# Routed experts: register-addressed weight loads, scattered slot results and a six-plane read in a two-layer transformer kernel

### Which function is being tuned?

```python
x = x + L0_xattn(layernorm(x), ctx)      # 1024 tokens x 256, 16 heads of 128
x = x + L0_ffn(layernorm(x))             # routed experts: the change is around this
x = x + L1_xattn(layernorm(x), ctx)
x = x + L1_ffn(layernorm(x))             # 7 routed and 1 shared expert
...
def L0_ffn(x):                           # E, M = 28, 176;  TOP_K = 6
    scores = softmax(x @ gate_weight.T)
    topk_w, topk_idx = top_k(scores, 6)
    topk_w = topk_w / topk_w.sum(-1, keepdims=True)
    cw = zeros((T, 28)).at[arange(T)[:, None], topk_idx].add(topk_w)
    for e in range(28):
        h = silu(x @ w_gate[e]) * (x @ w_up[e])
        y = y + cw[:, e, None] * (h @ w_down[e])
    return y
```

### What was edited?

Expert weights: SyncE reads the expert number of a slot into a register and issues two plain loads (gate/up, and down with 88 partitions). Token rows are gathered with 28 more columns that hold the routing weights; VectorE picks the slot's weight and ScalarE applies it when it copies the result. GpSimd scatters each result into one of six planes in token order. Attention 1 reads the six planes of a tile with one plain load, and VectorE sums them. One-hot matrices are built with one instruction per tile and kind on VectorE, and scaled on ScalarE.

```diff
-WROW = CH * PAIR + 2 * DIM
+XROW = DIM + E0
+TOK = TILES * P
+WB, XB, YBUF = 4, 3, 4
...
-        def gather_w(s_):
-
-            eng = nc.gpsimd
-            wait(eng, M0s["y_done"], s_ - WB + 1)
-            eng.indirect_dma_start(out=w_slot[s_ % WB], out_offset=None, in_=d["w0"],
-                                   in_offset=bass.IndirectOffsetOnAxis(ap=w_row[:, s_:s_ + 1], axis=0)).then_inc(w_in[s_ % WB], 16)
-
         def gather_x(s_):
 
             eng = nc.gpsimd
             wait(eng, M0s["x_tr"], s_ - XB + 1)
+            wait(eng, M0s["w_mul"], s_ - XB + 1)
             eng.indirect_dma_start(out=x_slot[s_ % XB], out_offset=None, in_=xs_d[:, :],
                                    in_offset=bass.IndirectOffsetOnAxis(ap=x_row[:, s_:s_ + 1], axis=0)).then_inc(x_in0[s_ % XB], 16)
 
+        def scatter_y(s_):
 
             eng = nc.gpsimd
+            eng.wait_ge(M0s["y_cp"], s_ + 1)
+            if s_ == 0:
+                eng.wait_ge(M0s["x_row"], 2)
+            eng.indirect_dma_start(out=yt_d[:, :], out_offset=bass.IndirectOffsetOnAxis(ap=y_row[:, s_:s_ + 1], axis=0),
+                                   in_=y_f[s_ % YBUF], in_offset=None).then_inc(y_out[s_ % YBUF], 16)
...
         def m0_pool():
 
             S, eng = M0s, nc.gpsimd
-            eng.wait_ge(S["w_row"], 1)
-            for s_ in range(WB):
-                gather_w(s_)
             eng.wait_ge(S["x_row"], 1)
             eng.wait_ge(S["xs_out"], 16 * TILES)
-            for s_ in range(WB + 1):
+            eng.wait_ge(S["cw_out"], 16)
+            for s_ in range(XB):
                 gather_x(s_)
-            for s_ in range(WB, SLOTS):
-                gather_w(s_)
-                if s_ + 1 < SLOTS:
-                    gather_x(s_ + 1)
+            for s_ in range(SLOTS):
+                scatter_y(s_)
+                if s_ + XB < SLOTS:
+                    gather_x(s_ + XB)
...
             def take_y(s_):
                 eng.wait_ge(S["y_done"], s_ + 1)
                 wait(eng, y_out[s_ % YBUF], 16 * (s_ // YBUF))
-                nc.scalar.copy(y_f[s_ % YBUF], ps[:, Y0B[s_ % 2], 0:DIM]).then_inc(S["y_cp"], 1)
+                eng.wait_ge(S["w_sum"], s_ + 1)
+                nc.scalar.activation(y_f[s_ % YBUF], ps[:, Y0B[s_ % 2], 0:DIM], ACT.Copy,
+                                     scale=w_sum[:, s_ % 2:s_ % 2 + 1]).then_inc(S["y_cp"], 1)
...
             for t in range(TILES):
+                hot_values(eng, t)
                 wait(eng, S["ids"], t - 1)
-                for k in range(TOP0):
-                    nc.vector.tensor_scalar(hotP[t % 2][:, k, :], row0, place_of[:, t, k:k + 1], None, ALU.is_equal)
-                    last = nc.vector.tensor_scalar(hotS[t % 2][:, k, :], row0[:, 0:SLOTS2], slot_of[:, t, k:k + 1],
-                                                   tokid[:, t:t + 1], ALU.is_equal, ALU.mult)
-                last.then_inc(S["hot"], 1)
+                nc.vector.tensor_tensor(hotS[t % 2], rowb[:, 0:SLOTS2].unsqueeze(1).to_broadcast([P, TOP0, SLOTS2]),
+                                        slot_of[:, t, :].unsqueeze(2).to_broadcast([P, TOP0, SLOTS2]),
+                                        ALU.is_equal).then_inc(S["hot_s"], 1)
...
+            def weigh(s_):
+                eng.wait_ge(x_in0[s_ % XB], 16 * (s_ // XB + 1))
+                if s_ == 0:
+                    eng.wait_ge(S["e_row"], 2)
+                wait(eng, S["w_sum"], s_)
+                nc.vector.scalar_tensor_tensor(w_mul, row0[:, 0:E0], e_all[:, s_:s_ + 1], x_slot[s_ % XB][:, DIM:XROW],
+                                               ALU.is_equal, ALU.mult).then_inc(S["w_mul"], 1)
+                eng.wait_ge(S["w_mul"], s_ + 1)
+                wait(eng, S["y_cp"], s_ - 1)
+                nc.vector.tensor_reduce(w_sum[:, s_ % 2:s_ % 2 + 1], w_mul, AX.X, ALU.add).then_inc(S["w_sum"], 1)
...
             for s_ in range(SLOTS):
-                sp.wait_ge(M0s["y_cp"], s_ + 1)
-                sp.dma_start(ys_d[s_ * P:(s_ + 1) * P, :], y_f[s_ % YBUF]).then_inc(y_out[s_ % YBUF], 16)
+                e_ = sp.value_load(e_row[0:1, s_:s_ + 1], min_val=0, max_val=E0 - 1)
+                wait(sp, M0s["y_done"], s_ - WB + 1)
+                sp.dma_start(gu_w[s_ % WB], d["gu"][bass.ds(e_, 1)].rearrange("e p (c n) -> p (e c) n", c=CH)).then_inc(
+                    w_in[s_ % WB], 16)
+                sp.dma_start(dn_w[s_ % WB][0:HALFM], d["wd"][bass.ds(e_, 1)].rearrange("e (c p) n -> p (e c) n", c=2)).then_inc(
+                    w_in[s_ % WB], 16)
...
+            for i in range(YBUF):
+                sp.wait_ge(y_out[i], 16 * len(range(i, SLOTS, YBUF)))
+            for t in range(TILES):
+                wait(sp, L2["sum"], t - 1)
+                sp.dma_start(got[t % 2], yt_d[0:TOP0 * TOK, :].rearrange("(k t p) n -> t p k n", t=TILES, p=P)[t]).then_inc(
+                    got_in[t % 2], 16)
```

More of the change, by code:

```diff
@@ L76, in program @@
         R = sb("R", [P, 29696], F32R)
-        F = sb("F", [P, 15872])
+        F = sb("F", [P, 14976])
         ps = ctx.enter_context(nc.psum_tensor("ps", [P, 8, 512], FP32))
-        xs_d = nc.dram_tensor("xs", (TILES * P, DIM), FP32, kind="Internal").ap()
-        ys_d = nc.dram_tensor("ys", (SLOTS * P, DIM), FP32, kind="Internal").ap()
+        xs_d = nc.dram_tensor("xs", (TILES * P, XROW), FP32, kind="Internal").ap()
+        yt_d = nc.dram_tensor("yt", (TOP0 * TOK + YBUF * P, DIM), FP32, kind="Internal").ap()
         class Cut:
@@ L132, in program @@
         m = Cut(R, tail_r)
-        hotP = [m.take(TOP0, P) for _ in range(2)]
+        hotV = [m.take(TOP0, P) for _ in range(2)]
         hotS = [m.take(TOP0, SLOTS2) for _ in range(2)]
@@ L165, in program @@
         w = Cut(F, slot_at[0])
[L166 to L170, removed]
+        gu_w, dn_w = [w.take(CH, PAIR) for _ in range(WB)], [w.take(2, DIM) for _ in range(WB)]
+        x_slot = [w.take(XROW) for _ in range(XB)]
         xT_f = [w.take(CH, P) for _ in range(2)]
+        sg_at = w.at
         sg_f, h_f = [w.take(M0) for _ in range(2)], [w.take(M0) for _ in range(2)]
@@ L174, in program @@
         y_f = [w.take(DIM) for _ in range(YBUF)]
-        same_f = w.take(TILES * TOP0 * E0).rearrange("p (t k e) -> p t k e", t=TILES, k=TOP0)
+        ids = w.take(3, SLOTS)
+        hot_f = [sb(f"hot{i}", [P, TOP0, P], BF16) for i in range(2)]
+        slot_end = w
         w = Cut(F, slot_at[0])
-        got = [[w.take(DIM) for _ in range(TOP0)] for _ in range(2)]
+        got, y_sum = [w.take(TOP0, DIM) for _ in range(2)], w.take(DIM)
         xn_two = [w.take(DIM) for _ in range(2)]
@@ L196, in program @@
         top8 = v.take(TILES, 8)
-        row0, tokid = v.take(P), v.take(TILES)
+        row0, tokid = v.take(P), v.take(TILES + 1)
         ends = [v.take(16 + E0) for _ in range(3)]
@@ L200, in program @@
         picked = v.take(TILES, 8)
-        slot_of, place_of, rank_w = (v.take(TILES, TOP0) for _ in range(3))
+        slot_f, place_f, value = (v.take(TILES, TOP0) for _ in range(3))
+        rank_of = v.take(TOP0)
+        w_mul, w_sum = v.take(E0), v.take(2)
         bd_raw = sb("bd_raw", [P, DIM])
@@ L204, in program @@
         onesb, trib = sb("ones", [P, P], BF16), sb("tri", [P, P], BF16)
-        w_row, x_row = sb("w_row", [P, SLOTS], U32), sb("x_row", [P, SLOTS], U32)
-        y_row = sb("y_row", [P, TILES, TOP0], U32)
+        w = slot_end
+        e_row, e_all = sb("e_row", [1, SLOTS], U32), w.take(SLOTS)
+        x_row, y_row = sb("x_row", [P, SLOTS], U32), sb("y_row", [P, SLOTS], U32)
+        slot_of, place_of = sb("slot_of", [P, TILES, TOP0], BF16), sb("place_of", [P, TILES, TOP0], BF16)
+        rowb = sb("rowb", [P, P], BF16)
+        spare = sb("spare", [P, SLOTS2])
         g = Cut(sb("gate_work", [P, 3 * TILES * 32]))
@@ L222, in program @@
         AT[0]["wvo_l2"] = sem("at0_wvo_l2")
-        L2 = sems("l2", "sum bn mv eps rstd xn tr h l")
+        L2 = sems("l2", "sum add bn mv eps rstd xn tr h l")
         got_in = [sem(f"got_in{i}") for i in range(2)]
-        M0s = sems("m0", "gw_split logits gate e mask pos ecol erow hot ids w_row x_row rank "
-                   "x_tr xT gu_done silu mul h_tr hT y_done y_cp xs_out")
+        M0s = sems("m0", "gw_split logits gate e mask pos ecol erow hot ids id_ops x_row "
+                   "x_tr xT gu_done silu mul h_tr hT y_done y_cp xs_out cw cw_out w_mul w_sum e_row eq hot_s")
         w_in, x_in0 = [sem(f"w_in{i}") for i in range(WB)], [sem(f"x_got{i}") for i in range(XB)]
@@ L737, in step @@
                 if t2 is not None:
-                    combine(t2, range(0, 3))
+                    combine(t2, 0)
                 t2 = ahead(L, t, 2)
                 if t2 is not None:
-                    combine(t2, range(3, TOP0))
+                    combine(t2, 1)
                     ln2_stats(t2)
@@ L786, in step @@
                     ln2_rstd(t2)
[L787 to L790, removed]
                 u = unit(L, t, g_, PC)
@@ L852, in before_at_dve @@
                 gains(L)
```

(150 more changed lines are left out.)

3 lines of the change are left out of this document (removed).

### What did one profiled run look like?

How to read it: one execution, slowest core, us unless ns; L and a number is a source line. 1 busy time by engine, 2 the same in 40 slices (tenths; PEclk the granted TensorE clock), 3 DMA queues, 4 the chain that set the end, 5 groups by cost and what they waited for, 6 DMA issues and landing times.

```text
span 1017.8 us, 16019 instructions
## 1 busy us (share of the span) xinstructions
PE 863.4 (85%) x5086; PEld 725.9 (71%) x5086; DVE 673.2 (66%) x1409; ACT 557.5 (55%) x1414; POOL 564.0 (55%) x616
## 2 busy tenths in 40 slices
PE   4799999999547888888788188889889998899997
PEld 3689999998535555565456167778778988688886
DVE  6989988888394223322223478789879884677765
ACT  4888888886102323333224177667667873555552
POOL 4766556555014655565553777576665664636440
PEclk9999999999757999999999579899989999899999
DMA  9310000000023988988986300010000100001001
GB/s 317 96 45 7 6 7 1 7 6 7 11 98 120 290 280 272 306 279 282 328 283 204 90 21 22 22 32 22 21 23 7 56 2 32 32 32 63 31 0 42
DMA packets 42302, 96.76 MB, mean 95 GB/s; under 512 B 6025, under 2 KB 24849, under 8 KB 42225
## 3 DMA queue, kind: packets, MB, share of 16 engines
q0 software_dynamic: 16704, 62.83, 19.5%
q1 hardware_dynamic: 25520, 32.98, 9.5%
HBM read 83.86 MB, written 11.93 MB: 94 GB/s over the span
## 4 chain that ended last, share of the span: by engine, by line
PE 53%; DVE 13%; DMA 13%; POOL 9%; issue 8%; ACT 3%; SPq 0%; DVEq 0%; POOLq 0%; ACTq 0%
PE ps L233 13%; PE ps L234 13%; PE ps L235 12%; DMA F_sb<-w,w_row_sb 12%; PE ps L1052 5%; POOL F_sb L932 4%; PE ps L1068 3%; POOL small_sb L778 2%; PE ps L551 2%; PE ps L510 2%; PE ps L515 2%; DVE R_sb L1190 1%; POOL F_sb L780 1%; DVE x_sb L944 1%; DVE small_sb L687 1%
## 5 line engine op out<-in xcount | busy, mean ns | idle before, releaser
L233 PE MATMUL ps<-R_sb 128*128 128x256 f32 (+3 forms) x1064 | 362.2, 340 | 33.0 <-issue 5.3
L234 PE MATMUL ps<-R_sb 128*128 128x256 f32 (+3 forms) x1064 | 350.2, 329 | 0.0
L235 PE MATMUL ps<-R_sb 128*128 128x256 f32 (+3 forms) x1064 | 349.9, 329 | 0.0
L233 PEld LDWEIGHTS ps<-R_sb 128*128 128x128 f32 (+1 forms) x1064 | 210.2, 198 | 59.4 <-issue 20.1
L235 PEld LDWEIGHTS ps<-R_sb 128*128 128x128 f32 (+1 forms) x1064 | 209.9, 197 | 17.5
L234 PEld LDWEIGHTS ps<-R_sb 128*128 128x128 f32 (+1 forms) x1064 | 210.6, 198 | 13.2
L778 POOL TENSOR_TENSOR small_sb<-small_sb 128x8 f32<-128x8 f32 x64 | 105.7, 1651 | 75.7 <-DVE small_sb L689 75.6
L606 ACT ACTIVATE F_sb<-ps,small_sb 128x128 f32<-128x128 f32 x256 | 114.0, 459 | 45.1 <-POOL small_sb L772 44.8
L1052 PE MATMUL ps<-F_sb 128*128 128x352 f32 x300 | 108.6, 485 | 29.8 <-DMA F_sb<-w,w_row_sb 29.0
L911 POOL DMA_INDIRECT F_sb<-w,w_row_sb x75 | 71.0, 946 | 89.8 <-PE ps L1068 69.4
L1215 DVE TENSOR_TENSOR F_sb<-ps,F_sb 128x176 f32<-128x176 f32 x75 | 25.6, 341 | 117.2 <-ACT F_sb L1101 117.2
(11 more groups left out here) (190 smaller groups left out, 1670.8 us busy)
## 6 DMA issues: line engine op xcount, KB each, us to landing
ys<-F_sb SPq DMA_DIRECT2D x75, 128.0 KB, 4.1
F_sb<-w SPq DMA_DIRECT2D x8, 770.0 KB, 4.4
F_sb<-wo SPq DMA_DIRECT2D x4, 1024.0 KB, 9.0
F_sb<-wvT SPq DMA_DIRECT2D x4, 512.0 KB, 6.8
F_sb<-wq SPq DMA_DIRECT2D x4, 512.0 KB, 10.0
F_sb<-wq SPq DMA_DIRECT2D x2, 1024.0 KB, 9.8
F_sb<-w,w_row_sb POOLq DMA_INDIRECT x75, 6.3
F_sb<-xs,x_row_sb POOLq DMA_INDIRECT x75, 5.4
```

Of the source, the lines that this page charges most:

```text
L233: nc.tensor.matmul(out, lH, rH, start=start, stop=False, skip_group_check=True)
L234: nc.tensor.matmul(out, lH, rL, start=False, stop=False, skip_group_check=True)
L235: return nc.tensor.matmul(out, lL, rH, start=False, stop=stop, skip_group_check=True)
```

### How fast was the old version?

| | before |
|---|---|
| median of 3 runs | 1022.86 us (1021.44 to 1028.42) |
| profiled execution, its time / its span | 1019.59 us / 1017.8 us |
| TensorE busy | 863.4 us (85%) |
| VectorE, ScalarE, GpSimd busy | 673.2, 557.5, 564.0 us |
| chain that ended last | PE 53%, DVE 13%, DMA 13%, POOL 9%, issue 8%, ACT 3% |
| of it, DMA of the expert weights (w to F) | 12% |
| of it, POOL at L932 (gathers of the results) | 4% |
| weight gathers, L911 | 75 times, 6.3 us from issue to landing |
| row gathers, L918 | 75 times, 5.4 us from issue to landing |
| stores of the results | 75 times, 128.0 KB, 4.1 us from issue to landing |

### What was predicted before the run?

The prediction took a closed ring of GpSimd and TensorE to bound the slot loop: 7.4 us a turn, 540 us, 298 us more than before. 1023 + 298 - 45 = 1276 us; it predicted 1275 us, between 1160 and 1380 us.

### Faster or slower?

The kernel now needs 27.7% more time.

The change made the kernel slower: 1303.97 us (1302.53 to 1313.92, 4 runs) against 1022.15 us (1018.31 to 1028.42, 4 runs) of the kernel before, a ratio of 1.277 (95% interval 1.273 to 1.282). The profiled execution has a span of 1300.8 us, 283.0 us more than before.

A forecast was written before the change was run, and what follows sets the result against it.

The forecast's parts named there:

- the ring: Slot loop: GpSimd scatters slot s before issuing gather s+3, whose rows TensorE needs before the next result; one turn per slot.
- What bounds the loop: Slot loop: with weight gathers off GpSimd and 82 KB of padding off each slot, weights should no longer bound it.
- The length of a turn: Slot loop: one turn per slot takes 7.4 us, 540 us for 73 turns, against 3.2 us a slot before.
- The fixed part: Slot loop, per turn: copy 0.37, GpSimd issue 1.25, gather 2.82, TensorE 0.22 + 0.86, hand-overs 0.2; 5.7 us.
- Contention of the gather with scatter and weight loads: Slot loop: scatter and weight loads start at the same moment as the gather, estimated at 1.2 us more.
- The clock: Slot loop: TensorE busy under half of the time, so a clock like 0.59 and 0.62, about another 0.5 us.
- The gains elsewhere: Outside the slot loop: 20 us before the first softmax, about 20 more in the chain, 5 from one-hots; 45 us.
- The sum: Whole kernel: 1023 us before, plus 298 us for the slot loop, less 45 us gained elsewhere, is 1276 us.
- The way to the other side: Slot loop: rows arrive in time, two GpSimd issues set 2.5 us, 188 us; kernel 924 us; faster by over 1%: 0.06.

### Why was the prediction right?

The forecast was 1275 us, between 1160 and 1380, and slower with a chance of 0.92; it came to 1303.97 us. The main cause of the outcome is the ring that the prediction named: GpSimd waits for the result of slot s before it issues the row gather of slot s+3, and TensorE, in its own order, waits for those rows before the down product of slot s+1. This ring is closed once per slot and takes 7.49 us, where a slot took 3.2 us. When only the order of scatter and gather was exchanged, the time fell from 1304 to 1069.82 us; with a fourth row buffer as well it was 998.21 us; and with the row gathers of the kernel before made to wait for the result of slot s in the same way, its weight gathers behind them, that kernel went from 1025.11 to 1192.17 us (one run), without scatters and without weight loads through SyncE.

Step by step:

- What bounds the loop. That weight loads would stop being the limit was right for the changed kernel: TensorE's idle time for weights went from 29 us to nothing that the page lists. With the exchange and the fourth buffer DMA share rose to 0.83 and weights cost 13.6 us of waiting again, but 9.2 us of that was one wait, behind loads of attention 1's weights in SyncE's order; rows cost 19.5 us.
- The length of a turn. Forecast 7.4 us, measured 7.49 us, but two terms were too small and one too large, so that the sum comes this close is luck. The fixed part was forecast at 5.7 us; a turn at full clock, in the kernel that had extra products to keep the clock up, showed 6.24 us (copy with the scaling 0.47 and not 0.37, TensorE 1.31 and not 1.08, hand-overs 0.31 and not 0.2, scatter 1.29 and not 1.25, gather 2.86 and not 2.82).
- Contention of the gather with scatter and weight loads. Forecast 1.2 us a turn, as an estimate that no row stood behind; measured about 0.6 us (7.49, less 6.24, less 0.65 for the clock), and this holds the slower gathers of the last slots. Over the first 50 turns of the kernel with extra products it was 0.35 us (6.59 less 6.24). This term was mis-sized, at least twice too large: in a loop that moves 112 GB/s rows landed 3.2 us after the issue in the median, and only in faster loops later, 4.1 us at 195 GB/s and 5.1 us at 248 GB/s.
- The clock. Forecast 0.5 us a turn, since TensorE would be busy under half of the time. It was busy 62% of it, since its work stretched with the clock (341 us in the loop, against 204 us in the kernel before), and the mean granted clock was 0.66. When six products were added to TensorE per slot, in the time in which it waits, the clock rose to 0.96, the mean turn fell from 7.49 to 6.84 us and the kernel from 1303.97 to 1260.02 us (one run). So 0.65 us of a turn are the clock's: the loop lost 48 us by it, of the 282.
- The gains elsewhere. Forecast 45 us, measured 3.6 + 14.7 + 20.5 = 38.8 us: the start of attention 1 gave 15 of the 20 us, the rest of it the 20 us, and the stage up to the row numbers, where the one-hot matrices are built, 4 of the 5 us.
- The sum. Forecast +298 us for the loop and, less the 45, +253 us in all; the loop stage cost +321.8 us and the total +282 us. 74 turns at 7.49 us take 554.0 us, 14 more than the 540 forecast for 73 turns. The other 10 us lie outside the turns: 12.1 us from the row numbers to the first scatter and 2.4 us from the last scatter to its landing, where the kernel before had 4.7 us outside its 242.
- The way to the other side, the ring not binding and 924 us, did not occur. Its pace of two GpSimd issues a slot is there in single turns of the kernel with the exchange and the fourth buffer (2.57 us from scatter to scatter), but the mean stayed at 3.36 us.

On the clock, the Trainium skill, "TensorE: Matmul & The Clock Gate", section "Part 1: The HAM clock gate", says that the array has two rates, 1.2 and 2.4 GHz, that idling puts it on the lower one, and that intermediate values are not rates of its own. The trace agrees: in the chain of the changed kernel at the end of the loop the four pieces of a down product take 1.71 us and those of the next slot 0.88 us.

```profile
864.67 1.71 PE ps L1064 x4
...
868.93 0.88 PE ps L1064 x4
```

The 0.66 of the loop is therefore a mean over stretches at one rate and at the other, and this fits that the extra products in TensorE's wait brought 44 us, where a whole clock step in each turn (transpose and down 2.39 less 1.31 us, 74 times) would have brought some 80.

On the gather, the Trainium skill, "DMA: Bandwidth & Descriptors", section "Anatomy of one DMA — SWDGE (gpsimd) path", puts the fixed cost of a transfer at about 2.0 us, most of it the wait for the receipt of the last write. No run here splits the time that way. The floor that the runs do show is near it: 2.6 us at best from the start of the issuing instruction (itself 0.94 us) to the landing, in the kernel before with the row gathers made to wait, and 2.7 us in the changed kernel.

### What carries over to other kernels?

When a store or scatter joins a queue that also issues the next loads, write down which result its wait needs, and then which load stands behind it; if that load feeds anything ahead of the next result in another engine's program order, the two orders close a ring and its full latency is paid per turn. Sum the ring first, a few rows of the old trace suffice, and then set the loads ahead of the store and give them buffers enough that the length of the ring, divided by the slots that it then serves, is below the pace you want: here an exchange of two issues was worth 234 us and a fourth buffer 72 us more. A stage in which no engine and no DMA queue is near its limit (here TensorE 62% busy, the DMA engines 38%) is a sign of such a ring. And look at every load that shares the order of the queue: once the ring was out of the way, one 15 us pause in the loop stood behind loads for the next layer.

### What did the runs show of the hardware beyond that?

The last slots were slower than the rest in the changed kernel, in that with extra products and in the kernel before with the ring. Row gathers of the changed kernel, from 320 to 720 us and from 720 us on (from issue to landing, least, median and most):

```profile
DMA to landing us min/median/max: 2.8/3.1/7.0
```

```profile
DMA to landing us min/median/max: 2.9/4.0/4.2
```

In the kernel before with the ring the same two numbers were 2.8 and 3.6 us. The given inputs fill 60 of the 75 slots (the pairs of each expert divided by 128 and rounded up, summed over 28 experts); in the other 15 all 128 rows of a gather come from one and the same row of memory. That 128 reads of one row land 0.8 to 0.9 us later than 128 reads of scattered rows fits the place where it begins, but no run isolated it, so it stays open. Besides, the issue of a scatter took GpSimd 0.99 us and that of a gather 0.97 us, with 0.30 us between two of them, so a scatter costs GpSimd hardly more to issue than a gather.
